# Peak of the keys through TensorE, key weights split earlier, and four smaller moves in a two-layer transformer kernel

## The chip, the cores and the metric

The kernel runs on one core of a Trainium2 chip, in one launch. The metric is the device time of that launch in microseconds; lower is better. Engines: PE is TensorE, DVE VectorE, ACT ScalarE, POOL GpSimd, SP SyncE (which only issues transfers).

## The reference

Two modulated blocks work on x, 4 batches of 1024 tokens of 256 numbers, in float32. Layer 0 is an attention over agents and an expert-choice network (48 experts, each takes 128 tokens and adds its result back). Layer 1, on which most of the change bears, is cut here to its core:

```python
def _softmax_kernel_feats(data, proj, is_query):
    data_dash = jnp.einsum('bnhd,md->bnhm', data * dn, proj)
    diag = jnp.sum(jnp.square(data), axis=-1, keepdims=True) * (dn * dn) / 2.0
    mx = jnp.max(data_dash, axis=-1, keepdims=True) if is_query else jnp.max(data_dash)
    return ratio * (jnp.exp(data_dash - diag - mx) + EPS_KERN)

# encoder: 16 heads of 64
qf, kf = feats(q, proj, True), feats(k, proj, False)
kv = jnp.einsum('bnhm,bnhd->bhmd', kf, v)
attn = jnp.einsum('bnhm,bhmd->bnhd', qf, kv) / jnp.einsum('bnhm,bhm->bnh', qf, kf.sum(1))[..., None]
out1 = _layernorm(x + attn @ Wo, ln1_g, ln1_b)
y = _layernorm(out1 + elu(out1 @ W1 + b1) @ W2 + b2, ln2_g, ln2_b)
# x = x + ga * y; then a second modulated layernorm and a network with
# hidden + (cos(theta) w_re + sin(theta) w_im) * w_im * sin(theta + 0.1 hidden) * 0.1
```

The maximum over all keys, `mx`, is one number for the whole tensor.

## The kernel before

The program is a row of stages: the front and the experts' choice, the experts (`expert_choice`, to 507 us), the keys (`performer_keys`, 513 to 870), the queries (`performer_queries`, to 1236), the networks (to 1643). Each stage is a block with one instruction stream per engine, written out by hand in the order in which it runs; engines wait for one another by semaphores. At the end of a block every engine drains and meets the others; then `clear_signals` drains again (L97), clears the semaphores and meets once more (L99).

In the key stage the 4096 tokens are 32 tiles of 128, in 8 groups (`NG`) of 4 tiles (`G`). A group is loaded from two partial sums that the experts scattered into DRAM (L1416, L1419); DVE adds them (`both_sums`, L1480), joins them to x, makes layernorm statistics and rows; PE turns the rows (`turn`, L1666); ACT writes the high part of the turned rows and DVE the low part (`turned_low`, L1504). Two projections follow for each tile, "key" and "dash", each of three products (high by high, low by high, high by low; L1344 to L1346), whose weights are split into high and low parts at the start of the stage (ACT L1648, DVE L1509). ACT squares the keys, DVE makes `k_half_diag`, the row peaks and the shifted dash (L1513, L1520, L1521). At a group's end DVE takes the peak of its four tiles (`k_tile_peak`, L1528), POOL reduces it over the partitions (L1448, L1449), and DVE derives the reference for the exponentials (`refer`, L1538 to L1543). ACT exponentiates; PE adds the outer products into `k_acc` (`sums`, L1685) and, by ones, the features' total (`total`, L1696). DVE takes `k_acc` and the total out (`add_sums`, L1554 to L1564).

All PE results but `k_acc` go through `k_ring`, two slots in PSUM. Use number u has slot u % 2, and before it PE waits until the use two earlier has been read:

```python
def take(u):
    if u >= 2:
        kind, i = order[u - 2]
        pe.wait_ge(freed[kind], i + 1)
freed = {"turn": turn_low, "key": squared, "dash": shifted, "total": total_used}
```

`key_ring_order` lists the uses: four times key and dash of the next group, then turn of the group after that, then total of this group.

In the query stage POOL adds a bias to all of x in four passes (L1818) after one gated product (L1814), while DVE normalises the queries (L1842 to L1862). In the networks DVE makes row vectors (L2544 to L2546) in the first item and the wave's constants (`wave_start`, L2517 to L2530) behind it, ahead of the statistics for `ff_rows` (L105), which ACT scales (L2277) for PE to turn (L2613).

## Time and profile before

| | |
|---|---|
| median of 3 runs | 1642.57 us (1641.53 to 1649.5) |
| profiled execution, its time | 1645.18 us |
| profiled execution, its span | 1643.5 us |
| PE busy, weight loads | 1479.6 us, 1219.5 us |
| DVE, ACT, POOL busy | 1167.2, 698.2, 536.0 us |
| mean granted TensorE clock | 0.939 |

The span runs from the first to the last instruction of the profiled execution; the device time has a little more around it. Times in rows count from the start of the span. A bracket at the end of a row is the time that the engine stood idle before the instruction, and what ended it.

### The profile page before, as it was taken

How to read it: one execution, taken by the hardware profiler on the slowest of the kernel's cores; microseconds unless marked ns; L12 is line 12 of the kernel's file. 1: busy time of each engine (PE TensorE's matmuls, PEld its weight loads, DVE VectorE, ACT ScalarE, POOL GpSimd, SP SyncE). 2: the span in 40 equal slices, each digit the busy share in tenths (PEclk: the TensorE clock that was granted, in tenths of full speed). 3: DMA queues.
4: the chain of work that ended last, by engine and by line, in shares of the span. 5: the costliest groups of instructions: out<-in, count | busy, mean ns of one | idle time of the engine just before them, and what ended most of it. 6: DMA issues, size and time to landing. Idle time of an engine off the chain costs nothing. (4 is left out here: it accounts for less than half of the span.)

```text
span 1643.5 us, 23406 instructions
## 1 busy us (share of the span) xinstructions
PE 1479.6 (90%) x8607; PEld 1219.5 (74%) x8607; DVE 1167.2 (71%) x2252; ACT 698.2 (42%) x1291; POOL 536.0 (33%) x520
## 2 busy tenths in 40 slices
PE   8876659999991899999986999999998999989997
PEld 6443549999991666666645788888887889979996
DVE  6665885774003678878638878787886888899995
ACT  2054125546552132222222333333345777767774
POOL 2412025555551022222314000000004555547666
PEclk8877669999995799999998999999999999999999
DMA  6544819999954011111013000000103100000001
GB/s 205 232 162 163 282 59 277 269 294 277 286 137 138 26 39 39 39 39 39 26 52 115 1 26 27 26 26 27 65 13 93 52 27 14 1 1 27 14 27 39
DMA packets 121777, 152.00 MB, mean 92 GB/s; under 512 B 13584, under 2 KB 89528, under 8 KB 120640
## 3 DMA queue, kind: packets, MB, share of 16 engines
q1 hardware_dynamic: 108448, 129.55, 24.0%
q0 software_dynamic: 9216, 12.59, 4.3%
q10 hardware_dynamic: 4000, 8.37, 1.4%
q8 instruction: 68, 1.11, 0.3%
q14 instruction: 45, 0.37, 0.1%
HBM read 116.10 MB, written 33.60 MB: 91 GB/s over the span
## 5 line engine op out<-in xcount | busy, mean ns | idle before, releaser
L2357 POOL TENSOR_TENSOR ff_hid_lo<-ff_hid,ff_hid_hi 128x512 fp32r<-128x512 f32 x128 | 174.3, 1365 | 159.1 <-ACT ff_hid_hi L2269 157.7
L1230 PE MATMUL h_ps<-xT,w 128*128 128x128 f32 x1536 | 203.9, 287 | 1.1 <-ACT xT L938 1.1
L1230 PEld LDWEIGHTS h_ps<-xT,w 128*128 128x128 f32 x1536 | 191.0, 199 | 9.5 <-issue 9.5
L2638 PE MATMUL ff_down<-ff_w_hi,ff_hid_hi 128*128 128x256 f32 x512 | 146.8, 287 | 7.6 <-POOL ff_hid_lo L2357 4.5
L2639 PE MATMUL ff_down<-ff_w_lo,ff_hid_hi 128*128 128x256 f32 x512 | 145.3, 284 | 0.0
L2640 PE MATMUL ff_down<-ff_w_hi,ff_hid_lo 128*128 128x256 f32 x512 | 145.2, 284 | 0.0
L1344 PE MATMUL k_ring<-w_hi,hT_hi 128*128 128x512 f32 x256 | 120.0, 469 | 10.7 <-DVE hT_lo L1504 6.4
L1685 PE MATMUL k_acc<-wide_rows,hk 128*128 128x512 f32 x256 | 119.7, 599 | 4.5 <-ACT wide_rows L1629 4.5
L1111 DVE TENSOR_TENSOR yT<-yT_ps,b2T 128x256 f32<-128x256 f32 x48 | 20.4, 425 | 140.4 <-PE yT_ps L1244 137.3
L1344 PE MATMUL q_ring<-w_hi,hT_hi 128*128 128x512 f32 x256 | 109.9, 429 | 9.9 <-PEq L99 6.8
L2044 PE MATMUL q_out_ps<-kv_sums,wide_rows 128*128 128x256 f32 x512 | 115.5, 379 | 0.0
L1620 ACT ACTIVATE k_squares<-k_ring 128x1024 f32<-128x1024 f32 x32 | 32.8, 1025 | 186.3 <-PE k_ring L1346 186.3
L2638 PEld LDWEIGHTS ff_down<-ff_w_hi,ff_hid_hi 128*128 128x128 f32 x512 | 98.2, 192 | 14.8 <-POOL ff_hid_lo L2357 6.8
L2624 PE MATMUL ff_ring<-ff_rowsT_hi,ff_w_hi 128*128 128x512 f32 x256 | 102.4, 400 | 4.8 <-DVE ff_hid L2449 2.8
L2044 PEld LDWEIGHTS q_out_ps<-kv_sums,wide_rows 128*128 128x128 f32 x512 | 96.3, 190 | 13.2
L116 POOL TENSOR_TENSOR key_totals<-key_totals,minus_half 128x4 f32<-128x4 f32 x2 | 3.9, 1952 | 313.3 <-DVE key_totals L111 313.3
L944 ACT ACTIVATE act_h<-h_ps,b1T 128x128 f32<-128x128 f32 x384 | 104.4, 393 | 1.4 <-PE h_ps L1230 1.4
L1345 PE MATMUL k_ring<-w_lo,hT_hi 128*128 128x512 f32 x256 | 103.1, 403 | 0.0
L1346 PE MATMUL k_ring<-w_hi,hT_lo 128*128 128x512 f32 x256 | 102.9, 402 | 0.0
L2625 PE MATMUL ff_ring<-ff_rowsT_lo,ff_w_hi 128*128 128x512 f32 x256 | 101.9, 398 | 0.0
L1345 PE MATMUL q_ring<-w_lo,hT_hi 128*128 128x512 f32 x256 | 101.8, 398 | 0.0
L1346 PE MATMUL q_ring<-w_hi,hT_lo 128*128 128x512 f32 x256 | 101.8, 398 | 0.0
(436 smaller groups left out, 3620.4 us busy)
## 6 DMA issues: line engine op xcount, KB each, us to landing
w<-in_L_ffn_W_dram SPq DMA_DIRECT2D x48, 1024.0 KB, 6.0
w<-in_L_ffn_W_dram SPq DMA_DIRECT2D x48, 256.0 KB, 7.8
expert_sum_dram<-f_zero SPq DMA_DIRECT2D x8, 1024.0 KB, 15.3
x<-in_L_attn_x_dram SPq DMA_DIRECT2D x4, 1024.0 KB, 13.2
h_dram<-hg SPq DMA_DIRECT2D x8, 512.0 KB, 2.9
hk<-expert_sum_dram SPq DMA_DIRECT2D x8, 512.0 KB, 4.5
hT_hi<-expert_sum_dram SPq DMA_DIRECT2D x8, 512.0 KB, 5.4
h_dram<-hk SPq DMA_DIRECT2D x8, 512.0 KB, 6.1
```

Of the source, the lines that this page charges most:

```text
L944: last = act.activation(act_h[:, e % 2, s * KD + c, :], h_ps[:, e % 2, s * KD + c, :], ACT.Gelu, bias=b1T[:, e * S + s, c:c + 1])
L1230: last = pe.matmul(h_ps[:, e % 2, s * KD + c, :], w1[:, e % RING, s, k, c::KD], xT[:, e % 2, k, :], start=(k == 0), stop=(k == KD - 1))
L1344: pe.matmul(out, x[0], w[0][:, cols], start=start, stop=False)
L1345: pe.matmul(out, x[0], w[1][:, cols], start=False, stop=False)
L1346: return pe.matmul(out, x[1], w[0][:, cols], start=False, stop=stop)
L1685: last = pe.matmul(acc[:, k, cols], hk[:, n % KV_RING, j, k * P:(k + 1) * P], dash[:, n % 2, j, cols], start=(j == 0), stop=(j == G - 1))
L2044: last = pe.matmul(out_ps[:, i % 2, 0:D], qnT[:, i % 2, c, :], kv_out(i // TB)[:, c, :], start=(c == 0), stop=(c == CH - 1))
L2357: pool.tensor_tensor(hid_lo[:, m % PARTS, :], hid[:, m % WHOLES, :], hid_hi[:, m % PARTS, :].bitcast(F32), ALU.subtract).then_inc(part_low, 1)
L2624: pe.matmul(slot(u), high[:, d, cols], x[n % 2][:, d, :], start=(d == 0), stop=False)
L2638: pe.matmul(into, hid_hi[:, m % PARTS, tile], high[:, c, :], start=(c == 0 and j % 2 == 0), stop=False)
L2639: pe.matmul(into, hid_hi[:, m % PARTS, tile], low[:, c, :], start=False, stop=False)
L2640: last = pe.matmul(into, hid_lo[:, m % PARTS, tile], high[:, c, :], start=False, stop=(c == CF - 1 and j % 2 == 1))
```

## The change

1. **Key weights.** Both weights of the key stage are loaded while the last experts run (SP, once the outputs of the first 43 and 45 experts are biased), and split there: the high parts on ACT after experts 44 and 46, the low parts on DVE at experts 45, 46 and 47. They lie at a fixed address; the slots of the ring of expert weights are rotated by three.
2. **First key group tile by tile.** SP loads four tiles of the first partial sum and ACT's queue four of the second. DVE sums, normalises and splits them one tile at a time, in between one another; PE turns each tile into `k_acc`; POOL makes four powers, then the sums of the second group (`group_sums(1)`).
3. **Peak through TensorE.** POOL's two instructions for the peak go. PE turns the column of peaks into a row (`peak_turn`), DVE reduces the row (`peak_of_row`), PE spreads the number over the partitions with ones (`spread_peak`), DVE copies the column and counts `peak_all`. The use "peak" joins the ring.
4. **No drain.** The experts' block ends without POOL's drain.
5. **x passes.** The bias passes over x become eight, each behind the normalisation (`normed`) of its four tiles; the gain of the second layernorm is gated on POOL there as well, instead of on DVE in the networks. The first queries' loads stand ahead of the vectors' on SP.
6. **Network constants.** The wave's constants, the elu bias and the row vectors are made on DVE at experts 32 to 35.
7. **Last group.** The features of its fourth tile go into the total by a second matmul pair instead of POOL's addition.

On PE, at the boundary between groups 2 and 3 of the key stage, counted from 0, (`k_ring` is the two-slot ring, `k_acc` the outer products, `hk` a group's rows, `k_all` the features' sum), before:

```order
L1685 MATMUL k_acc<-wide_rows,hk 128x512 x2
L1666 MATMUL k_ring<-ident,hk 128x128 x8
L1685 MATMUL k_acc<-wide_rows,hk 128x512 x4
L1696 MATMUL k_ring<-k_all,ones 128x512 x2
L1344 MATMUL k_ring<-w_hi,hT_hi 128x512
L1345 MATMUL k_ring<-w_lo,hT_hi 128x512
L1346 MATMUL k_ring<-w_hi,hT_lo 128x512
```

After:

```order
L1823 MATMUL k_ring<-ident,hk 128x128 x8
L1844 MATMUL k_acc<-wide_rows,hk 128x512 x4
L1855 MATMUL k_ring<-k_all,ones 128x512 x2
L1863 MATMUL k_ring<-ident,k_tile_peak 1x128
L1421 MATMUL k_ring<-w_hi_49,hT_hi 128x512
L1422 MATMUL k_ring<-w_lo_50,hT_hi 128x512
L1423 MATMUL k_ring<-w_hi_49,hT_lo 128x512
L1421 MATMUL k_ring<-w_hi_49,hT_hi 128x512
```

Between `total` (L1696, now L1855) and the next group's first key stands the peak's turn, L1863; in the ring, total is now two uses ahead of that key.

On DVE, at the same boundary (`k_row_peak` and `k_tile_peak` are peaks of rows and tiles, `kv_sums` and `key_totals` the sums that are kept), before:

```order
L1520 TENSOR_REDUCE k_row_peak<-k_ring 128x1
L1521 TENSOR_TENSOR wide_rows<-k_ring,k_half_diag 128x1024
L1528 TENSOR_REDUCE k_tile_peak<-k_row_peak 128x1
L1504 TENSOR_TENSOR hT_lo<-k_ring,hT_hi 128x1024
L1556 SCALAR_TENSOR_TENSOR kv_sums<-kv_sums,k_ratio,k_acc 128x1024 x2
L1564 SCALAR_TENSOR_TENSOR key_totals<-key_totals,k_ratio,k_ring 128x1024
L1538 COPY key_peak<-pool_max 128x1
L1543 TENSOR_SCALAR k_neg_peak<-key_peak 128x1
```

After:

```order
L1643 TENSOR_REDUCE k_row_peak<-k_ring 128x1
L1644 TENSOR_TENSOR wide_rows<-k_ring,k_half_diag 128x1024
L1649 TENSOR_REDUCE k_tile_peak<-k_row_peak 128x1
L1627 TENSOR_TENSOR hT_lo<-k_ring,hT_hi 128x1024
L1653 TENSOR_REDUCE k_peak_row<-k_ring 1x1
L1683 SCALAR_TENSOR_TENSOR kv_sums<-kv_sums,k_ratio,k_acc 128x1024 x2
L1691 SCALAR_TENSOR_TENSOR key_totals<-key_totals,k_ratio,k_ring 128x1024
L1659 COPY pool_max<-k_ring 128x1
L1665 COPY key_peak<-pool_max 128x1
L1670 TENSOR_SCALAR k_neg_peak<-key_peak 128x1
```

The reduce over the peak's row, L1653, stands ahead of the copies that free `k_acc` and the total (L1556 and L1564, now L1683 and L1691); the copy L1659 behind them takes the spread column.

The diff, cut to its core:

```diff
-            with nc.Block() as block:
+            with nc.Block(no_gpsimd_drain=True) as block:
...
+                    for i, weights in enumerate((a["L1_attn_Wk"].rearrange("(k p) h d -> p k (h d)", p=P), g.folded[0].rearrange("(k p) n -> p k n", p=P))):
+                        sp.wait_ge(y_biased, SPLIT_AT - 2 + 2 * i)
+                        sp.dma_start(g.key_raw[i][:], weights).then_inc(key_w_in[i], 16)
...
+                        if e == SPLIT_AT - 1:
+                            key_high(0)
+                        if e == SPLIT_AT + 1:
+                            key_high(1)
...
+                        if e == SPLIT_AT or e == SPLIT_AT + 1:
+                            key_low(0, e - SPLIT_AT)
+                        if e == E - 1:
+                            for k in range(KD):
+                                key_low(1, k)
...
+                        if e == CONSTS_AT:
+                            dve.wait_ge(cols_in, 16 * (3 + 2 * KD + 4))
+                            wave_angles()
+                        if e == CONSTS_AT + 1:
+                            wave_parts()
+                        if e == CONSTS_AT + 2:
+                            wave_offsets()
+                        if e == CONSTS_AT + 3:
+                            elu_rows()
...
-    order = [("turn", 0)]
+    order = []
     for n in range(-1, NG):
         for j in range(G):
             if n + 1 < NG:
@@ -1367,6 +1444,8 @@
             order.append(("turn", min(n + 2, NG)))
         if n >= 0:
             order.append(("total", n))
+        if n + 1 < NG:
+            order.append(("peak", n + 1))
...
+        peak_line = lambda n: slot(use["peak", n])[0:1, 0:P]
+        peak_column = lambda n: slot(use["peak", n])[:, P:P + 1]
+        freed = {"turn": turn_low, "key": squared, "dash": shifted, "total": total_used, "peak": peak_all}
...
-                def peak_of(n):
-                    pool.wait_ge(peak_part, n + 1)
-                    pool.tensor_tensor(g.pool_spare[:], tile_peak[:], tile_peak[:], ALU.add).then_inc(carried, 1)
-                    pool.partition_all_reduce(g.pool_max[:], tile_peak[:], P, bass.bass_isa.ReduceOp.max).then_inc(peak_all, 1)
+                def group_sums(n):
+                    h, x = hk[:, n], g.x[:, n * G:(n + 1) * G, :]
+                    pool.wait_ge(first_in[n], 16)
+                    pool.wait_ge(second_in[n], 16)
+                    pool.tensor_tensor(h, h, landing(n), ALU.add).then_inc(summed, 1)
+                    pool.wait_ge(summed, 1)
+                    pool.tensor_tensor(h, h, mod[:, 0:1, GB, :].to_broadcast([P, G, D]), ALU.mult).then_inc(summed, 1)
+                    pool.wait_ge(summed, 2)
+                    pool.tensor_tensor(x, x, h, ALU.add).then_inc(summed, 1)
...
+                def peak_of_row(n):
+                    dve.wait_ge(peak_turned, n + 1)
+                    dve.reduce_max(peak_row[:], peak_line(n), AX.X).then_inc(peak_rowed, 1)
...
-                    dve.wait_ge(peak_all, n + 1)
+                    dve.wait_ge(peak_spread, n + 1)
+                    v(dve.tensor_copy(g.pool_max[:], peak_column(n)))
+                    dve.sem_inc(peak_all, 1)
...
+                tile_sums(0)
+                tile_statistics(0)
+                tile_sums(1)
+                tile_rows(0)
+                tile_statistics(1)
+                tile_sums(2)
+                tile_turned_low(0)
+                tile_rows(1)
+                tile_statistics(2)
+                tile_sums(3)
+                tile_rows(2)
+                tile_turned_low(1)
+                tile_statistics(3)
+                diag(0)
+                shift(0)
+                tile_rows(3)
+                tile_turned_low(2)
...
+                    peak_of_row(n + 1)
...
+                        if n == NG - 1:
+                            last = pe.matmul(slot(u)[:, cols], g.ones[:], dash[:, n % 2, G - 1, cols], start=False, stop=True)
...
+                def peak_turn(n):
+                    pe.wait_ge(peak_part, n + 1)
+                    take(use["peak", n])
+                    pe.matmul(peak_line(n), tile_peak[:], g.ident[:], start=True, stop=True).then_inc(peak_turned, 1)
+
+                def spread_peak(n):
+                    pe.wait_ge(peak_rowed, n + 1)
+                    pe.matmul(peak_column(n), g.ones[0:1, :], peak_row[:], start=True, stop=True).then_inc(peak_spread, 1)
...
+                        if n >= 0 and j == 0:
+                            spread_peak(n)
+                        if n < 0 and j + 1 < G:
+                            tile_turn(j + 1)
...
+                    if n + 1 < NG:
+                        peak_turn(n + 1)
...
-                pool.wait_ge(ln2_b_in, 16 * B)
-                pool.tensor_tensor(mod[:, :, SA, :], mod[:, :, GA, :], mod[:, :, SA, :], ALU.mult).then_inc(x_shift, 1)
-                pool.wait_ge(x_shift, 1)
-                for b in range(B):
-                    x = g.x[:, b * TB:(b + 1) * TB, :]
-                    pool.tensor_tensor(x, x, mod[:, b:b + 1, SA, :].to_broadcast([P, TB, D]), ALU.add)
+                pool.wait_ge(ln2_in, 16 * 2 * B)
+                for i, s in enumerate((SA, CA)):
+                    pool.wait_ge(normed, i + 2)
+                    pool.tensor_tensor(mod[:, :, s, :], mod[:, :, GA, :], mod[:, :, s, :], ALU.mult).then_inc(ln2_gated, 1)
+                pool.wait_ge(ln2_gated, 1)
+                for n in range(NG):
+                    pool.wait_ge(normed, n + 4)
+                    x = g.x[:, n * G:(n + 1) * G, :]
+                    pool.tensor_tensor(x, x, mod[:, n // 2:n // 2 + 1, SA, :].to_broadcast([P, G, D]), ALU.add)
```

## Rows read from the trace of the kernel before

**Rows 1.** The page, part 1: busy us, share of the span, instructions of each engine.

```profile
PE 1479.6 (90%) x8607; PEld 1219.5 (74%) x8607; DVE 1167.2 (71%) x2252; ACT 698.2 (42%) x1291; POOL 536.0 (33%) x520
```

**Rows 2.** Stretches of the span: busy us of each engine (instructions), granted clock, DMA.

```profile
575.00:840.00 265.00, 265.00 (x960) 176.71 (x959) 200.78 (x249) 67.04 (x84) 59.89 (x40) 1.00 0.11 34
569.74:575.90 6.16, 6.16 (x15) 4.81 (x16) 0.31 (x2) 0.64 (x1) 0.38 (x1) 0.50 0.21 75
1331.54:1336.00 4.46, 4.46 (x28) 4.06 (x29) 4.10 (x14) 1.87 (x3) 1.44 (x3) 1.00 0.02 4
```

**Rows 3.** Timeline of all engines from 500 to 536 us, experts to keys.

```profile
513.37 0.38 SPq L1416 DMA_DIRECT2D hk<-expert_sum_dram  x1
...
518.54 1.23 DVE L1480 TENSOR_TENSOR hk<-hk,hT_hi 128x1024 f32<-128x1024 f32 x1 [18.53 <-DMA hT_hi<-expert_sum_dram]
...
529.33 4.48 DVE L1509 TENSOR_TENSOR w_lo<-wide_rows,w_hi 128x2048 fp32r<-128x2048 f32 x2
...
529.47 1.97 PE L1666 MATMUL k_ring<-ident,hk 128*128 128x128 f32 x8 [28.46 <-DVE hk L1499]
...
535.10 0.77 PE L1344 MATMUL k_ring<-w_hi,hT_hi 128*128 128x512 f32 x1 [3.66 <-DVE hT_lo L1504]
```

**Rows 4.** Timeline of PE from 565 to 571 us, second key group.

```profile
569.74 0.79 PE L1344 MATMUL k_ring<-w_hi,hT_hi 128*128 128x512 f32 x1 [2.77 <-DVE hT_lo L1504]
```

**Rows 5.** Timeline of all engines from 796 to 808 us, one group boundary.

```profile
801.26 1.88 PE L1696 MATMUL k_ring<-k_all,ones 128*128 128x512 f32 x4
...
801.47 2.47 DVE L1556 SCALAR_TENSOR_TENSOR kv_sums<-kv_sums,k_ratio,k_acc 128x1024 f32<-128x1024 f32 x2 [0.91 <-PE k_acc L1685]
...
802.58 0.79 PE L1344 MATMUL k_ring<-w_hi,hT_hi 128*128 128x512 f32 x1
...
803.86 1.27 DVE L1564 SCALAR_TENSOR_TENSOR modb<-modb,k_ratio,k_ring 128x1024 f32<-128x1024 f32 x1
...
805.16 0.38 POOL L1449 PARTITION_ALL_REDUCE pool_max<-k_tile_peak  x1 [6.44 <-issue]
```

**Rows 6.** Groups of DVE instructions by line: xcount, busy us, mean ns, idle before.

```profile
L1862 DVE SCALAR_TENSOR_TENSOR wide_rows<-wide_rows,q_inv 128x1024 f32<-128x1024 f32 x32 | 43.3, 1354 | 1.1
...
L1111 DVE TENSOR_TENSOR yT<-yT_ps,b2T 128x256 f32<-128x256 f32 x48 | 20.4, 425 | 140.4 <-PE yT_ps L1244 137.3 <-DVE lists L1003 2.9
...
L1848 DVE TENSOR_TENSOR q_shift<-q_top,q_half_diag 128x16 f32<-128x16 f32 x32 | 8.7, 271 | 1.1
...
L1042 DVE TENSOR_REDUCE edge_row<-order 16x1 f32<-16x128 f32 x3 | 0.8, 274 | 0.1
```

**Rows 7.** Timeline of all engines from 883 to 897 us, first queries.

```profile
885.45 2.63 DVE L1862 SCALAR_TENSOR_TENSOR wide_rows<-wide_rows,q_inv 128x1024 f32<-128x1024 f32 x1
887.08 15.36 POOL L1818 TENSOR_TENSOR x<-x,modb 128x2048 f32<-128x2048 f32 x3
...
890.37 2.10 DVE L1848 TENSOR_TENSOR q_shift<-q_top,q_half_diag 128x16 f32<-128x16 f32 x1
...
893.88 3.38 PE L2065 MATMUL q_ring<-wo,wide_rows 128*128 128x256 f32 x8 [5.67 <-DVE wide_rows L1851]
```

**Rows 8.** Timeline of all engines from 1262 to 1278 us, networks.

```profile
1262.07 1.79 DVE L2517 TENSOR_SCALAR ff_part<-ff_wav 128x8 f32<-128x8 f32 x1
...
1269.60 1.40 DVE L105 BATCH_NORM_STATS2 ff_st<-ff_rows 128x6 f32<-128x256 f32 x4
...
1277.50 0.90 PE L2613 MATMUL ff_ring<-ident,ff_rows 128*128 128x128 f32 x3 [6.08 <-ACT ff_rows L2277]
```

**Rows 9.** DMA issues: out<-in, queue, xcount, KB each, median us to landing.

```profile
hk<-expert_sum_dram SPq DMA_DIRECT2D x8, 512.0 KB, 4.5
...
lists<-logits_rows SPq DMA_DIRECT2D x24, 32.0 KB, 2.3
```

**Rows 10.** Instructions of line 845: duration ns min/median/max, first and last start.

```profile
L845 POOLq DRAIN  x1: 5242/5242/5242, 506.9 to 506.9; - x1
```

**Rows 11.** Instructions of line 97: the same columns.

```profile
L97 POOLq DRAIN  x5: 108/119/180, 94.2 to 1642.8; - x5
```

More of the change, by code:

```diff
@@ L596, with wave_tables @@
 FOLD_SLOT, ELU_SLOT, WAVE_SLOT = 3, 5, 7
+CONSTS_AT = 32
+B1, THETA, W_RE, W_IM, AMP, SINE, COSINE = range(7)
+TURN = 1.0 / (2.0 * 3.141592653589793)
+FULL = 6.283184
+STEP = 0.1 * TURN
+def wave_tables(g):
+    part = g.flip[:, 0:2 * CF].rearrange("p (i c) -> p i c", i=2)
+    return [part] + [g.flip[:, 2 * CF + i * CF * B:2 * CF + (i + 1) * CF * B].rearrange("p (c b) -> p c b", b=B) for i in range(3)]
 def expert_choice(nc, mk, g, a):
@@ new lines, in wave_parts @@
+                    def wave_parts():
+                        wav, (part, b1, offset, angle) = g.wav, wave_tables(g)
+                        for i, ahead in ((0, 0.0), (1, 0.25)):
+                            v(dve.tensor_scalar(part[:, i, :], wav[:, THETA, :], ahead, ROUND, ALU.add, ALU.add))
+                            v(dve.tensor_scalar(part[:, i, :], part[:, i, :], ROUND, ahead, ALU.subtract, ALU.subtract))
+                            v(dve.tensor_tensor(part[:, i, :], wav[:, THETA, :], part[:, i, :], ALU.subtract))
@@ L1402, in performer_keys @@
         own, next_in, rows_in = mk.sem("k_dve"), mk.sem("qw_in"), mk.sem("q_rows_in")
-        freed = {"turn": turn_low, "key": squared, "dash": shifted, "total": total_used}
+        peak_turned, peak_rowed, peak_spread = mk.sem("k_peak_turned"), mk.sem("k_peak_rowed"), mk.sem("k_peak_spread")
+        peak_row = t.sb("k_peak_row", [1, 1])
+        peak_line = lambda n: slot(use["peak", n])[0:1, 0:P]
+        peak_column = lambda n: slot(use["peak", n])[:, P:P + 1]
+        freed = {"turn": turn_low, "key": squared, "dash": shifted, "total": total_used, "peak": peak_all}
         with nc.Block() as block:
@@ L1457, in add_features @@
                     pool.tensor_tensor(k_all[:], e[:, 0, :], e[:, 1, :], ALU.add).then_inc(added, 1)
-                    for j in range(2, G):
+                    tiles = G if n < NG - 1 else G - 1
+                    for j in range(2, tiles):
                         pool.wait_ge(added, n * (G - 2) + j - 1)
                         pool.wait_ge(exp_done, n * G + j + 1)
-                        pool.tensor_tensor(k_all[:], k_all[:], e[:, j, :], ALU.add).then_inc(added if j < G - 1 else all_ready, 1)
-                power(0)
+                        pool.tensor_tensor(k_all[:], k_all[:], e[:, j, :], ALU.add).then_inc(added if j < tiles - 1 else all_ready, 1)
+                for j in range(G):
+                    tile_power(j)
+                group_sums(1)
                 power(1)
                 for n in range(NG):
-                    peak_of(n)
                     if n + 2 < NG:
@@ L1588, in _ @@
                         i = (n + 1) * G + j
[L1589 to L1592 removed]
+                        if i:
+                            diag(i)
+                            shift(i)
+                        if i == 1:
+                            tile_turned_low(3)
+                            v.mark(dve.tensor_reduce(f.h_sum[:, 0, :], first_sum[:].rearrange("p j k -> p k j"), AX.X, ALU.add))
+                        if n + 2 < NG:
+                            if n < 0 and j == 1:
+                                dve.wait_ge(summed, 3)
+                                statistics(1)
+                            elif n < 0 and j == 2:
+                                rows(1)
+                            elif n < 0:
+                                pass
+                            elif j == 0:
                                 both_sums(n + 2)
[L1594 removed]
+                            elif j == 1:
                                 join(n + 2)
                                 statistics(n + 2)
[L1597 removed]
+                            elif j == 2:
                                 rows(n + 2)
@@ L1629, in exps, with tile_turned_high @@
                         act.activation(e, e, ACT.Exp, bias=neg_peak[:]).then_inc(exp_done, 1)
-                act.wait_ge(w_in, 32)
-                for i in range(2):
-                    act.activation(w[i][0][:], raw[i], ACT.Copy).then_inc(w_high, 1)
-                turned_high(0)
+                def tile_turned_high(j):
+                    act.wait_ge(tile_turned, j + 1)
+                    for k in range(KD):
+                        last = act.activation(hT[0][:, 0, k, j * P:(j + 1) * P], first_turn[:, j, k], ACT.Copy, accum_out=first_sum[:, j, k:k + 1])
+                    last.then_inc(tile_high, 1)
+                for j in range(G):
+                    act.dma_start(first_landing[:, j, :], g.expert_sums[1][j * P:(j + 1) * P, :]).then_inc(tile_in[j], 16)
+                tile_turned_high(0)
                 for n in range(-1, NG):
@@ L1654, in take, with tile_turn @@
                         kind, i = order[u - 2]
-                        pe.wait_ge(freed[kind], i + 1)
+                        pe.wait_ge(freed[kind], i if kind == "turn" else i + 1)
+                def tile_turn(j):
+                    pe.wait_ge(tile_h, j + 1)
+                    for k in range(KD):
+                        last = pe.transpose(first_turn[:, j, k], hk[:, 0, j, k * P:(k + 1) * P], g.ident[:])
+                    last.then_inc(tile_turned, 1)
                 def turn(n):
@@ L2130, in performer @@
         f.sums = t.sb("kv_sums", [P, B, KD, HD])
-        f.w = [(t.sb(f"w_hi{i}", [P, KD, HD], F32R), t.sb(f"w_lo{i}", [P, KD, HD], F32R)) for i in range(2)]
+        t.sb("w_parts", [P, 4 * KD * HD])
+        f.w = g.key_w
         f.hT = (t.sb("hT_hi", [P, 2, KD, GT], F32R), t.sb("hT_lo", [P, 2, KD, GT], F32R))
```

202 lines of the change are left out of this document (107 added, 95 removed).

## The prediction

> **What bounds the kernel now.** I read the totals first: TensorE (PE) is busy 1479.6 of 1643.5 us, VectorE (DVE) 1167.2, GpSimd (POOL) 536.0 [rows 1]. So a change pays only where PE stands still or runs at the lower clock, and costs wherever it makes PE stand still. The table by stretches says where that is. From 575 to 840 us, groups 1 to 7 of the key stage, PE is busy 265.00 of 265.00 us at a granted clock of 1.00 (2.4 GHz), while DVE has work for 200.78 [rows 2]: there is nothing to win there, and a pause of PE is paid in full. After idle stretches of PE the granted clock is mostly 0.50 (1.2 GHz): I found five such windows behind waits of 2.8 to 6.1 us, from 3.40 to 6.80 us long, and one wait behind which it stayed at 1.00; one of the five stands here with that sixth [rows 2]. PE's work in them would have taken half as long, so they cost 3.0, 3.1 (the one shown, half of 6.16), 1.7, 1.7, 2.5 and 0 us, 2.0 in the mean.
>
> Next I looked for PE's gaps in the order of the program, with what released each. Between the experts and the keys PE idles 28.46 us: first load of the key stage at 513.37, DVE's first sum at 518.54, PE's transposes at 529.47. It waits 3.66 more for the low half of the activations, which DVE makes behind 4.48 us of weight splitting, so the first key matmul is at 535.10 [rows 3]; the second group's is at 569.74, behind 2.77 us of idling [rows 4]. In the queries PE waits 5.67 us for DVE [rows 7], in the networks 6.08 for `ff_rows` [rows 8].
>
> **The change, part by part.**
>
> *The key peak through TensorE.* The use "peak" is put between "total" and the next key in a ring of two slots. Before, the first key of a group had "turn" two uses ahead of it; now it has "total", and `take` makes PE wait until DVE has copied that total out. DVE also does `peak_of_row`, which waits for PE's `peak_turn` behind total, ahead of `add_sums` (both fences of order rows above). Behind the waiting key in PE's queue stand the spreading of the peak, and every dash and sum of the group; DVE waits for that spread, ScalarE (ACT) for DVE. I put the new order on the old clock [rows 5]. Total's matmuls begin at 801.26 and end at 803.14; the key began at 802.58, before DVE's two copies of `k_acc` (801.47, 2.47 us) and its copy of the total (803.86, 1.27 us) were through. Now the peak's matmul ends by about 803.2. The reduce over one row of 128 is not in the trace; the nearest row, over 16 rows of 128, takes 0.27 us [rows 6], and nothing bounds it below but 0. Then the two copies and the total's: 2.47 + 1.27, less the 0.08 by which they overlap in the rows, 3.66 us. The key starts at about 807.1, not 802.58: 4.5 us (4.2 to 5.0, without the reduce, and with 0.5 of signalling). The first dash then waits for the spreading matmul, at most one of total's four (0.47, [rows 5]), and a copy of one column, at most the 0.27 of the smallest rows shown: 0.4 (0.2 to 0.9 with signals). PE has then stood still for about 4 us, so the clock costs what it did after the gaps above, 2.0 (0 to 3.1). That is 6.9 us a boundary, at the six boundaries in which one group's total stands ahead of a next group that has its own (loop n = 1 to 6): **+41** (26 to 54). The all-reduce that goes away, 6.44 us from its issue [rows 5], released no idle PE in these groups and pays back nothing.
>
> *The first key group.* Four tiles are loaded by themselves, so DVE starts when 128 KB have landed, not 512. Between 2.3 us for 32 KB and 4.5 for 512 KB [rows 9] I take 3, so 516.4 for 518.54. To the first key lie three 128x256 passes (0.43 each, L1111 in [rows 6]), statistics of one tile (0.8: a quarter of the 1.40 at 1269.60 [rows 8] and three small instructions), the next tile's three passes, which cover POOL's power, two passes of rows, PE's two transposes (0.5, a quarter of 1.97 [rows 3]) and ACT's two copies, and a low half of 0.43 behind 2.1 us of other tiles' work: about 523.5 instead of 535.10. The weights' split no longer stands there. But the first group is then paced by DVE: 12 passes of 0.43, four statistics of 0.8, 12 more small passes, and 12 full passes of 1.2 [rows 3] for the four shifts, then statistics, rows and low half of group 1 (about 7), together 35 us, with 6 or 7 us of waiting for the other engines in turn. The second group's first key comes at about 560 rather than 569.74. ACT's split of the second weight beside the last experts may hold the last scatter by 0.7. Sum **-9** (-6.5; -11.6 if the first key's gain came through whole).
>
> *No drain.* At the end of the experts POOL's Drain at L845 takes 5242 ns [rows 10]. The edit removes this one; the Drain of the semaphore reset at L97 follows, 108 to 180 ns in all five places today [rows 11], but always behind another Drain. No row shows it as the first one behind an indirect scatter. The bounds are 0 and -5.2; I take **0**, since what L845 waited for is still there when L97 comes.
>
> *x passes.* POOL's passes over x start at 887.08, and beside them DVE's instructions are stretched: 2.63 us against a mean of 1.354 for L1862, 2.10 against 0.271 for L1848 [rows 6, 7]. The Trainium skill, page "SBUF — State Buffer", section "SBUF: two separate sides", says why: GpSimd and a DVE instruction with two SBUF inputs take one port pair by an exclusive lock, and "the other fully blocks". The stretched rows agree with that. These two alone lie ahead of the 5.67 us wait and make 3.1 of it. In eight pieces, each behind the normalisation of its tiles, the passes fall between instructions; I take 3.1, 1.1 of the later gap and 1.3 of clock: **-5.5** (-3.1; -8.7 if both gaps close).
>
> *Network constants.* From 1262.07 DVE works 6.7 us at the wave's constants (14 instructions, the first 1.79); then come the statistics of `ff_rows` (1269.60), for which PE waits 6.08 us until 1277.50 and runs on at half clock [rows 2, 8]. The constants now stand at experts 32 to 35, where DVE idles 140.4 us in all ahead of L1111 [rows 6]. At most 6.08 + 2.5; rows for the same wait will still be late by a little: **-7.5** (-4; -8.6).
>
> *The end of the keys.* The last group's fourth tile goes into total by matmul, +1.9 by the row of total [rows 5]; the query weights' split (4.5 as the earlier one, [rows 3]) moves ahead of the last sums, beside PE's work. Net **-1** (-2 to +2).
>
> Sum: 41 - 9 - 0 - 5.5 - 7.5 - 1 = +18. The profiled execution took 1645.18 us, 1.7 beyond its span, so it would take 1663; the median of the runs is 2.6 lower, 1642.57, and so the forecast is 1661.
>
> **Rivals.** (A) *The drain goes.* L97 stays at its 0.1 us; 5.2 less, 1656. For it: nothing in the rows makes the L97 Drain long. Against: it has never stood first. (B) *Pauses without clock loss.* 4.9 x 6 = 29, with the gains near their ends (-11, -8, -8, -1): 1644. For it the one gap at 1.00; against, five at half clock. (C) *The pause is absorbed*, the one that ends faster: DVE gets to the total sooner or later groups catch up, and only the gains stay, -23: 1620. It decides once a boundary costs under 23/6 = 3.8 us. Against it: PE has no idle time to catch up with [rows 2], and the copies alone take 3.66. (D) *POOL locks DVE in the first group.* `group_sums(1)`, three 128x1024 passes on POOL (2.6 each, half of a 128x2048 pass: 15.36 for three [rows 7]), beside a DVE that paces the group: some 6 or 7 us of the 9 lost, 1667. The row of 2.10 for 0.271 speaks for it; against it, many of DVE's passes there read PSUM. By the page's rule named above every DVE instruction with two SBUF inputs would wait for the whole pass, which is this rival in full, 1667.
>
> **How the numbers follow.** Forecast 0.45; A 0.20; B 0.12; C 0.10; D 0.13. The forecast's own range is 1652 to 1670, from its spread of pause and clock. B and C together hold 0.22, so the range runs from 1646, just above B, to 1674, above D with clock costs at their mean plus 1.1. A measurement of this kernel tells about 0.5% from no change, 8.2 us: the bounds are 1634.4 and 1650.8. Faster is C and the tail of the gains, 0.12; same is B and a tail, 0.14; slower the rest, 0.74.
>
> **What would show it.** Right: after each `peak_turn` in groups 2 to 7 a gap of some 4 us before the first key, released by DVE's copy of the total, with half clock behind it and a group period near 45 us for 38.6; first key near 523.5, second group near 560; Drain L97 of about 5 us at 507; the query gap under 3; no 6 us gap at `ff_rows`. Wrong: the first key of a group following total without idling, or the gap there shorter than 3.8 us with the clock at 1.00.

## The result and the profile after

The changed kernel takes 1661.86 us in the median of 4 runs (1660.56 to 1662.35), against 1642.13 of 4 for the kernel before: 1.010 of it, with a 95% interval of 1.0079 to 1.0121. The forecast was 1661 in a range of 1646 to 1674. In a second comparison, made later beside the experiments, it took 1669.15 against 1645.12, 1.0155 (1.0113 to 1.0198). The profiled execution has a span of 1660.6 us, 17.2 more than before.

The page's totals of the kernel after, to be held against [rows 1]; busy us of each engine, its share, its instructions:

```profile
PE 1496.5 (90%) x8643; PEld 1225.0 (74%) x8643; DVE 1156.1 (70%) x2287; ACT 699.0 (42%) x1303; POOL 537.0 (32%) x514
```

PE is busy for 17 us more and DVE for 11 less, on 36 and 35 instructions more. PE's 36 are the peak's turns and spreads and the last total's second pair, under 10 us; the rest is not broken down here.

Four stretches of the kernel after, the same view as [rows 2] (PE, PEld, DVE, ACT and POOL busy, then the granted clock, DMA):

```profile
575.00:840.00 265.00, 239.33 (x825) 156.31 (x823) 179.10 (x237) 51.86 (x70) 48.83 (x24) 0.94 0.11 34
603.64:610.46 6.82, 5.58 (x13) 4.00 (x14) 1.09 (x1) 0.09 (x1) 0.00 (x0) 0.50 0.27 95
835.74:839.16 3.42, 3.42 (x10) 2.64 (x9) 0.00 (x0) 0.00 (x0) 0.00 (x0) 0.50 0.00 0
905.07:925.00 19.93, 17.50 (x91) 14.75 (x92) 16.47 (x22) 5.89 (x8) 0.00 (x0) 1.00 0.76 252
```

Between 575 and 840 us PE was busy 265.00 of 265 at a clock of 1.00; now it is busy 239.33 at 0.94. The second row is the first of the windows at 0.50 (1.2 GHz) behind the six pauses, the third row the last of them, and the fourth the first two tiles of queries at 1.00.

One boundary of the kernel after, between groups 1 and 2 counted from 0, timeline of all engines; [rows 5] are the same place five boundaries later:

```profile
598.83 1.88 PE L1855 MATMUL k_ring<-k_all,ones 128*128 128x512 f32 x4
...
600.64 0.38 PE L1863 MATMUL k_ring<-ident,k_tile_peak 128*1 128x128 f32 x2
601.06 0.28 DVE L1653 TENSOR_REDUCE k_peak_row<-k_ring 1x1 f32<-1x128 f32 x1 [2.94 <-PE k_ring L1863]
601.27 2.33 DVE L1681 COPY kv_sums<-k_acc 128x1024 f32<-128x1024 f32 x2
603.53 1.20 DVE L1688 COPY key_totals<-k_ring 128x1024 f32<-128x1024 f32 x1
...
604.88 0.76 PE L1421 MATMUL k_ring<-w_hi,hT_hi 128*128 128x512 f32 x1 [3.86 <-DVE key_totals L1688]
...
610.26 0.46 PE L1867 MATMUL k_ring<-k_peak_row,ones 1*128 1x1 f32 x2
...
610.76 0.16 DVE L1659 COPY pool_max<-k_ring 128x1 f32<-128x1 f32 x1 [6.03 <-PE k_ring L1867]
...
611.12 0.47 PE L1421 MATMUL k_ring<-w_hi,hT_hi 128*128 128x512 f32 x1 [0.40 <-DVEq L1660]
```

It reads as the prediction's working does. Total runs from 598.83, the peak's turn stands behind it (600.64). DVE has idled 2.94 us for that turn, reduces its row in 0.28, then takes `k_acc` out in 2.33 and the total in 1.20. The first key starts when that copy is through (604.88, "DVE key_totals L1688" in the bracket), 3.86 us after PE's last matmul. The spreading matmul follows the key's twelve, DVE copies the column at 610.76, and the first dash (611.12) waits 0.40 us for that.

The start of the key stage, timeline of all engines, beside [rows 3], and the second group's first key beside [rows 4]:

```profile
507.65 2.36 POOL L923 DMA_INDIRECT expert_sum_dram<-y,slot  x1 [0.15 <-issue]
513.82 1.77 SPq L1511 DMA_DIRECT2D hk<-expert_sum_dram  x4
...
516.70 0.43 DVE L1596 TENSOR_TENSOR hk<-hk,wide_rows 128x256 f32<-128x256 f32 x1 [8.12 <-DMA wide_rows<-expert_sum_dram]
...
521.26 0.69 PE L1811 MATMUL k_acc<-ident,hk 128*128 128x128 f32 x2 [16.17 <-DVE hk L1607]
...
523.71 0.80 PE L1421 MATMUL k_ring<-w_hi,hT_hi 128*128 128x512 f32 x1 [1.76 <-DVE hT_lo L1612]
```

```profile
559.75 0.76 PE L1421 MATMUL k_ring<-w_hi,hT_hi 128*128 128x512 f32 x1 [0.82 <-DVE hT_lo L1627]
```

The last matmul of the experts ends at 505.09 here and at 501.01 before. From there the first key is 18.6 us away (34.1 before) and the second group's 54.7 (68.7 before).

The queries' first wait, all engines, beside [rows 7]; and the wait at `ff_rows` in the networks, PE alone, beside [rows 8]:

```profile
905.07 0.47 PE L1421 MATMUL q_ring<-w_hi,hT_hi 128*128 128x512 f32 x1 [2.35 <-PEq L99]
...
912.09 0.18 DVE L2028 TENSOR_TENSOR q_shift<-q_top,q_half_diag 128x16 f32<-128x16 f32 x1
...
917.45 1.23 DVE L2042 SCALAR_TENSOR_TENSOR wide_rows<-wide_rows,q_inv 128x1024 f32<-128x1024 f32 x1
...
922.55 0.67 PE L2245 MATMUL q_ring<-wo,wide_rows 128*128 128x256 f32 x2 [2.36 <-DVE wide_rows L2031]
```

```profile
1297.21 1.09 PE L2753 MATMUL ff_ring<-ident,ff_rows 128*128 128x128 f32 x8 [1.02 <-ACT ff_rows L2449]
```

L2028 (L1848 before) takes 0.18 us, not 2.10, and L2042 (L1862 before) 1.23, not 2.63; PE waits 2.36 instead of 5.67, and 1.02 instead of 6.08.

I cut both spans at the same matmuls (the first projection of the experts, the last of the experts, the first keys of groups 1 and 7 counted from 0, the first query, the first query of the second group of four tiles, the first of the last tile but one, the end), so that the differences add up to the whole:

| stretch | before, us | after, us | difference | forecast |
|---|---|---|---|---|
| up to the experts' first projection | 224.2 | 228.1 | +3.8 | 0 |
| experts | 276.8 | 277.0 | +0.2 | 0 |
| to the first key of group 1 | 68.7 | 54.7 | -14.1 | -9 |
| six boundaries, to the first key of group 7 | 232.8 | 275.5 | +42.7 | +41 |
| last group, to the first query | 67.7 | 69.8 | +2.1 | -1 |
| first group of queries | 50.4 | 40.1 | -10.3 | -5.5 |
| middle of the queries | 281.4 | 281.4 | 0.0 | 0 |
| end of the queries and the networks | 441.4 | 434.1 | -7.3 | -7.5 |
| sum | | | +17.2 | +18 |

### The profile page after: what moved, and what is told of

The parts are those of the page before. It is cut to its first block and busy times, and to the rows that moved or that the text cites. A ratio compares the mean times of both kernels' runs of the same rounds, so it can differ in the third digit from the quotient of the medians.

```text
span 1660.6 us, 23511 instructions
## 1 busy us (share of the span) xinstructions
PE 1496.5 (90%) x8643; PEld 1225.0 (74%) x8643; DVE 1156.1 (70%) x2287; ACT 699.0 (42%) x1303; POOL 537.0 (32%) x514
## 5 line engine op out<-in xcount | busy, mean ns | idle before, releaser
L1423 PE MATMUL k_ring<-w_hi,hT_lo 128*128 128x512 f32 x256 | 106.6, 416 | 0.0
L1422 PE MATMUL k_ring<-w_lo,hT_hi 128*128 128x512 f32 x256 | 106.5, 416 | 0.0
L2779 PEld LDWEIGHTS ff_down<-ff_w_lo,ff_hid_hi 128*128 128x128 f32 x512 | 97.8, 191 | 4.0
L2766 PE MATMUL ff_ring<-ff_rowsT_hi,ff_w_lo 128*128 128x512 f32 x256 | 100.6, 393 | 0.0
```

The lines of the kernel that those rows point to most:

```text
L1423: return pe.matmul(out, x[1], w[0][:, cols], start=False, stop=stop)
L2766: last = pe.matmul(slot(u), low[:, d, cols], x[n % 2][:, d, :], start=False, stop=(d == KD - 1))
L2779: pe.matmul(into, hid_hi[:, m % PARTS, tile], low[:, c, :], start=False, stop=False)
```

## The experiments

The theory to be tested was that the six pauses are made by the ring: the first key waits for the total to be copied out, and DVE comes to that copy behind the peak's row. The rival was that the round trip of the peak from PE to DVE and back costs this much wherever it stands. Each kernel is the changed one with one edit, unless it is said otherwise. Ratios are to the kernel before, run on the same chip; the changed kernel had 1.010 in one such comparison and 1.0155 in another, so differences of a few us are read from the stretches of the traces, not from these ratios.

**The peak ahead of total.**

```diff
+        if n + 1 < NG:
+            order.append(("peak", n + 1))
         if n >= 0:
             order.append(("total", n))
-        if n + 1 < NG:
-            order.append(("peak", n + 1))
...
-                        if n >= 0 and j == 0:
-                            spread_peak(n)
...
-                        for k in range(KD):
-                            sums(n, G - 1, k)
-                        total(n)
+                        sums(n, G - 1, 0)
                     if n + 1 < NG:
                         peak_turn(n + 1)
+                    if n >= 0:
+                        sums(n, G - 1, 1)
+                    if n + 1 < NG:
+                        spread_peak(n + 1)
+                    if n >= 0:
+                        total(n)
```

DVE copies the column at the end of `peak_of_row`, ahead of `add_sums` (not shown in the cut).

> The changed kernel with the peak's use placed ahead of total in the ring, the peak's turn and spread between and behind the last sums, and the column copied ahead of add_sums; nothing else differs. Ring theory (the six pauses come from the first key waiting for the total to be copied out, behind the peak's row on VectorE): no gap over 1 us ahead of the first key in groups 2 to 7, the 42.7 us of the six boundaries come back, about 1619 (1614 to 1625). Rival (the round trip of the peak from TensorE to VectorE and back is what costs, wherever it stands): PE still idles some 3 us at each boundary, 1640 or more.

It took 1621.86 us against 1646.64, 0.9873 (0.9813 to 0.9934). One boundary, all engines:

```profile
594.94 0.38 PE L1863 MATMUL k_ring<-ident,k_tile_peak 128*1 128x128 f32 x2
...
595.77 0.27 DVE L1653 TENSOR_REDUCE k_peak_row<-k_ring 1x1 f32<-1x128 f32 x1
...
597.16 0.38 PE L1867 MATMUL k_ring<-k_peak_row,ones 1*128 1x1 f32 x2
...
597.58 0.16 DVE L1655 COPY pool_max<-k_ring 128x1 f32<-128x1 f32 x1 [1.54 <-PE k_ring L1867]
...
598.89 0.79 PE L1421 MATMUL k_ring<-w_hi,hT_hi 128*128 128x512 f32 x1
```

The peak goes through PE between the last sums, and the first key (598.89) has no bracket: it waits for nothing. The six boundaries take 237.6 us, 38 less than in the changed kernel. The round trip alone does not cost what the pauses do.

**The peak on GpSimd again.**

```diff
-        if n + 1 < NG:
-            order.append(("peak", n + 1))
...
+                    peak_of(n)
                     if n + 2 < NG:
                         power(n + 2)
```

> The changed kernel with the peak on GpSimd again (all-reduce, no use in the ring), everything else as changed. Both theories expect the boundaries of the kernel before, 38.8 us a group, about 1619; the ring theory expects it within 3 us of the run with the peak ahead of total, the rival expects it to be far faster than that one.

It took 1619.36 us, 0.9825 (0.9778 to 0.9873), with 231.6 us for the six boundaries and 38.4 for a group, as before. Against the run above it is 6.0 us shorter there, 1.0 a boundary: that much the peak's own matmuls and waits cost when they stand well. This kernel keeps all of the change but the peak, and it is 27 us faster than the kernel before.

**add_sums first.**

```diff
                     if n >= 0:
+                        peak_of_row(n)
                         refer(n)
...
-                    peak_of_row(n + 1)
                 add_sums(NG - 1)
```

> The changed kernel with add_sums ahead of peak_of_row on VectorE; the ring's order stays, so the first key still waits for the total. Ring theory: the copies start about 2.1 us earlier, the gap ahead of the first key shrinks from 3.9 to 1.8 us; 13 us less if the lower clock behind it stays (1649), 25 less if a gap that short leaves the clock alone (1637). Rival: the peak's round trip starts later, so no gain, 1660 or more.

It took 1642.99 us in 10 runs, 0.9978 (0.9958 to 0.9997); the six boundaries take 254.6 us, 21 less than in the changed kernel. PE's row at the boundary shown above:

```profile
603.03 0.47 PE L1421 MATMUL k_ring<-w_hi,hT_hi 128*128 128x512 f32 x1 [1.64 <-DVE key_totals L1688]
```

The wait stays, with the same copy as its releaser, but is 1.64 us long instead of 3.86, because the copy comes earlier. The lower clock follows two of the six shorter gaps, not all: the groups take 41.7 us, and 43.1 where it does. So the 21 us lie between the two sums of the expectation, 13 and 25.

**The wait alone, on the kernel before.**

```diff
                     if i % G == 0:
                         pe.wait_ge(turn_low, n + 1)
+                    if kind == "key" and i % G == 0 and n >= 2:
+                        pe.wait_ge(total_used, n - 1)
```

> The kernel before with one line more: TensorE waits, ahead of the first key of groups 2 to 7, until the total of two groups back has been copied out. No peak on TensorE, nothing else. Ring theory: the wait alone makes the pause; by the rows of before the copy ends at 805.13 and the key began at 802.58, so some 2.2 us of idling at each of six boundaries, and with 0 to 2 us of lower clock 13 to 27 us slower than the kernel before. Rival (the round trip of the peak is what costs): within 3 us of before.

It took 1658.15 us against 1645.11, 1.0088 (1.0056 to 1.0121): 13 us for one wait in six places. Timeline at the first of them, DVE's copy of the total and the key behind it:

```profile
615.52 1.22 DVE L1561 COPY key_totals<-k_ring 128x1024 f32<-128x1024 f32 x1
...
616.84 0.47 PE L1344 MATMUL k_ring<-w_hi,hT_hi 128*128 128x512 f32 x1 [1.91 <-issue]
```

No peak goes through PE in this kernel, and PE idles 1.91 us all the same, until the copy is through; the six boundaries take 246.9 us, 14.0 more than in the kernel before.

**The pause filled.**

```diff
+                    if 0 <= n < NG - 2:
+                        warm(slot(use["peak", n + 1])[:, 512:1024], 15)
```

`warm` issues matmuls of 128x512 from the key weights.

> The changed kernel with 15 more matmuls of 128x512 on TensorE in each of the six pauses, into a part of the ring that nobody reads (their results are not used): about 3.4 of the 3.9 us are filled, the waits stay. If the lower clock behind the pause is a price of its own (2.0 us a boundary in the prediction, on top of the pause): the granted clock stays at 1.00 and each boundary falls by 2 to 3.4 us, 12 to 20 in all, against the changed kernel of this job. If the pause alone makes the 7 us: no change.

It took 1652.57 us in 10 runs, 1.0059 (1.0035 to 1.0083), 17 us less than the changed kernel in the same comparison. The first key at the same boundary, and the stretch over all six (columns as above):

```profile
600.62 0.47 PE L1421 MATMUL k_ring<-w_hi,hT_hi 128*128 128x512 f32 x1 [0.19 <-DVE key_totals L1688]
```

```profile
559.00:862.00 303.00, 295.84 (x1084) 195.27 (x1082) 204.52 (x266) 67.71 (x84) 56.01 (x27) 1.00 0.11 34
```

The key still waits for the total's copy, the clock stays at 1.00, and the six boundaries take 264.6 us, 10.9 less. The last of the six windows at 0.50 (835.74) stands behind the first key of group 7, and so in the next stretch, up to the first query: that takes 68.0 us here and 69.8 in the changed kernel. So the clock is a price of its own, 12.7 us in all or 2.1 a boundary, at the lower end of the 12 to 20 expected.

**The drain back.**

```diff
-            with nc.Block(no_gpsimd_drain=True) as block:
+            with nc.Block() as block:
```

> The changed kernel with GpSimd's drain at the end of the experts' block again. If the 5.2 us of the Drain are saved by leaving it out: 1667, and a Drain of 5 us again ahead of the one at L97. If the time is paid elsewhere (the step of the prediction that priced it at nothing): 1662, no difference.

It took 1673.5 us, 1.0165 (1.0121 to 1.0209). POOL's Drains in this kernel, at the block's end and at the reset (ns min/median/max, first and last start):

```profile
L862 POOLq DRAIN  x1: 5256/5256/5256, 511.0 to 511.0; - x1
```

```profile
L97 POOLq DRAIN  x5: 121/125/192, 97.3 to 1666.7; - x5
```

And the one at the reset in the changed kernel, where it stands first behind the scatter:

```profile
L97 POOLq DRAIN  x5: 121/125/188, 99.5 to 1660.0; - x5
```

The 5.26 us are there with the drain and nowhere without it: the reset's Drain takes at most 188 ns in the changed kernel, in all five places. With the drain back, the first key stands 24.0 us behind the experts' last matmul instead of 18.6.

**The x passes at once.**

```diff
-                    pool.wait_ge(normed, i + 2)
...
-                    pool.wait_ge(normed, n + 4)
```

> The changed kernel with the x passes and their gates no longer held until a normalisation is through: eight passes of 128x1024 on GpSimd one after the other as soon as the vectors are in. If the prediction's step is right (passes beside VectorE's two-input instructions stretch them), the stretch from the first query to the third group's first projection, 40.1 us now and 50.4 before, becomes 43 to 46 and the kernel is 3 to 6 us slower. Rival (what the queries gained came from the shorter gap ahead of them and the clock it left alone): no more than 1 us.

It took 1665.57 us, 1.0122 (1.0083 to 1.0162). DVE and PE beside GpSimd's passes, which run from 928.07:

```profile
930.69 2.08 DVE L2026 TENSOR_TENSOR q_shift<-q_top,q_half_diag 128x16 f32<-128x16 f32 x1
...
934.08 0.50 PE L1421 MATMUL q_ring<-w_hi,hT_hi 128*128 128x512 f32 x1 [3.81 <-DVE wide_rows L2029]
...
935.15 3.33 DVE L2036 SCALAR_TENSOR_TENSOR wide_rows<-wide_rows,key_totals 128x1024 f32<-128x1024 f32 x1
```

L2026 is the 0.18 us instruction of the queries (2.08 here), L2036 one of 1.23 (3.33 here), and PE's next gap is 3.81 us, 1.91 in the changed kernel. The stretch up to the second group of queries (the expectation calls it the third) takes 43.6 us, 3.5 more than with the passes held. The ratio alone couldn't have told: it lies between the two of the changed kernel.

**Group 1 summed on VectorE.**

```diff
-                group_sums(1)
...
-                                dve.wait_ge(summed, 3)
+                                both_sums(1)
+                                join(1)
                                 statistics(1)
```

> The changed kernel with the three passes that sum group 1 on VectorE instead of GpSimd. If GpSimd's passes hold VectorE's two-input instructions up in the first group (2.24 and 2.47 us for two rows of 0.48 beside them), their 3.75 us go and VectorE's own three passes, 3.7, come: the second group's first key stays within 1 us of 54.7 us behind the experts' last matmul. If they hold nothing up that matters, it comes 3 to 4 us later.

It took 1666.46 us, 1.0129 (1.0089 to 1.0168), and the second group's first key comes 56.6 us behind the experts, 1.9 later than in the changed kernel: between the two expectations. What the passes do to DVE is plain in the changed kernel, all engines:

```profile
534.81 2.39 POOL L1543 TENSOR_TENSOR hk<-hk,modb 128x1024 f32<-128x1024 f32 x1
535.24 2.24 DVE L1606 SCALAR_TENSOR_TENSOR hk<-x,k_mv,modb 128x256 f32<-128x256 f32 x1
...
537.28 2.43 POOL L1545 TENSOR_TENSOR x<-x,hk 128x1024 f32<-128x1024 f32 x1
...
537.52 2.47 DVE L1607 SCALAR_TENSOR_TENSOR hk<-hk,k_rstd,modb 128x256 f32<-128x256 f32 x1
...
540.38 0.50 PE L1421 MATMUL k_ring<-w_hi,hT_hi 128*128 128x512 f32 x1 [1.90 <-DVE hT_lo L1612]
```

Two instructions of 0.48 us take 2.24 and 2.47 while GpSimd's passes run, 3.75 us in all, and PE waits 1.90 for their tile. With the sums on DVE those 3.75 go, but DVE's own passes then stand in PE's way elsewhere:

```profile
555.07 0.77 PE L1421 MATMUL k_ring<-w_hi,hT_hi 128*128 128x512 f32 x1 [5.82 <-DVE wide_rows L1643]
```

So the hold-up is real, and moving the passes to DVE doesn't pay; whether later passes on GpSimd would was not tried.

**The wave's constants back.**

```diff
+                    if n == 0:
+                        wave_start()
```

> The changed kernel with the wave's 14 instructions on VectorE in the networks again, behind the first item. By the prediction's step TensorE's gap at the rows of item 2 returns (some 6 us and 2.5 at half clock) and the kernel is 5 to 8 us slower. Rival (the row vectors, 4.1 us, or the run-to-run spread of the networks made that gain): 0 to 3 us slower.

It took 1670.13 us (1662.99 to 1679.79), 1.0162 (1.0103 to 1.0222), too wide to tell 3 us from 7. The gap itself tells, PE alone:

```profile
1303.22 1.97 PE L2770 MATMUL ff_ring<-ident,ff_rows 128*128 128x128 f32 x8 [3.29 <-ACT ff_rows L2445]
```

It is 3.29 us, not the 6.08 of [rows 8], against 1.02 without the constants. In the run with the wait alone, whose networks are those of the kernel before, it is 3.29 too. From the start of the networks' 160th matmul to that of the 320th it takes 29.8 and 30.0 us in these two kernels, 27.0 in the ten executions without the constants, and 33.5 in the profile of the kernel before. The constants are worth 3 us, the upper end of the rival's 0 to 3; what made the gap of that one execution longer stays open.

**The changed kernel again.**

> The changed kernel as it is, once more, beside the kernel before: 1.008 to 1.012 of it. The stretch ahead of the experts, 224.2 us in the profile of before and 228.1 after with the same instructions, should come out anywhere between 224 and 232, if that difference is one of executions.

Its ratio was 1.0155, above what was expected. The stretch ahead of the experts took 230.2 us; over the thirteen profiles of this study it lies between 223.1 and 231.9, with the same instructions in it. The boundaries took 275.5 us again.

**The peak on GpSimd, with waits of PE filled.**

```diff
+                warm(slot(1)[:, 0:512], 16)
                 tile_turn(0)
...
+                        pe.wait_ge(tile_low, G)
+                        warm(acc[:, 0, 0:512], 13)
...
+                        take(use["turn", NG])
+                        for _ in range(28):
+                            pe.matmul(slot(use["turn", NG])[:, 0:P], g.ones[:], g.ident[:], start=True, stop=True)
```

> The kernel with the peak on GpSimd again and the rest as changed, with unused matmuls in three waits of TensorE: 16 of 128x512 ahead of the first tile of the keys, 13 ahead of the second group, 28 of 128x128 ahead of the last group's sums. If the clock follows what TensorE did before, the 20.5 us at half clock at the start of the keys, the 3.4 at the second group and the 6.8 at the last sums run at 1.00: 5 to 9 us less than without them, 0.976 to 0.979 of the kernel before. If VectorE paces the first group whatever the clock: 2 to 4 us less.

It took 1614.48 us against 1645.12, 0.9839 (0.9787 to 0.9892), short of the 0.976 to 0.979 of the first expectation, and no better a ratio than the 0.9825 of the kernel without the filling, in another comparison. Stretches up to the first key and on to the second group's, filled:

```profile
510.95:520.87 9.92, 6.46 (x18) 4.65 (x18) 6.51 (x21) 0.63 (x4) 1.35 (x2) 0.77 0.67 211
520.87:555.86 34.99, 29.51 (x124) 22.70 (x124) 30.92 (x51) 6.92 (x20) 9.63 (x7) 0.95 0.19 61
```

And without the filling: the window at half clock, and first key to second group's first key:

```profile
509.02:529.49 20.47, 6.35 (x17) 4.70 (x17) 10.15 (x31) 0.76 (x5) 3.40 (x4) 0.50 0.38 109
523.83:560.02 36.19, 27.59 (x111) 21.15 (x111) 30.90 (x51) 6.92 (x20) 9.62 (x7) 0.92 0.19 59
```

The clock rises within the filled wait, to 0.77 in the mean, and the first group then runs at 0.95 instead of 0.92. It takes 35.0 us instead of 36.2, only 1.2 less; DVE is busy for 30.9 in both, which fits a group that DVE paces. From the experts' last matmul to the first query the filled kernel takes 348.5 us, the other 352.3: 3.8 less, within the 2 to 4 of the second expectation. Both are faster than the kernel before and the changed one.

## Why the prediction was right, and where it was not

**The boundaries** (forecast +41, measured +42.7) are settled. The wait alone makes a pause on the kernel before, an earlier copy shortens it, another order of the ring removes it. The experiments also split the price, each step by the six boundaries' sums: from the peak on GpSimd (231.6) to the peak well placed (237.6) 6.0 us for its own matmuls and waits; on to the filled pause (264.6) 27.0 for standing still; on to the changed kernel (275.5) 10.9 for the clock.

The prediction cut the price otherwise. It had 4.5 x 6 = 27 for the later key; by the rows the key starts 6.05 us behind the first matmul of total (598.83 to 604.88), where it was 1.32 (801.26 to 802.58), and over the six boundaries that is 28.9 more. It had 0.4 x 6 = 2.4 for the dash behind the spread; what is left of the 33.0 up to the filled pause is 4.1. The wait itself is 0.40 us, as forecast; the spreading matmul takes PE's time besides. It had 2.0 x 6 = 12 for the clock, and 10.9 fall into this stretch, 1.8 into the next. So the terms held here, and not only their sum.

**The drain** is the step that failed: "I take 0, since what L845 waited for is still there when L97 comes". It is not: the edit saves 5.2 us, as rival A had it. Without the drain the reset's Drain stays at 0.2 us. The first group's own term was right: -14.1 with the drain's 5.2 in it leaves -8.9 for the -9, and with the drain back the second group's first key comes 59.9 us behind the experts instead of 68.7, 8.8 less. That the first key stands at 523.71 for 523.5 and the second group's at 559.75 for 560 is partly luck: the experts ended 4.1 us later than before, and the drain gave 5.2 back. With the drain back the first key comes 24.0 us behind the experts, where the prediction's times make it 22.5.

**Rival D**, POOL locking DVE, happened to 3.75 us, inside the first group's sum. By the lock that the prediction quoted from the Trainium skill, page "SBUF — State Buffer", section "SBUF: two separate sides", the loser blocks fully; the rows of 2.24 and 2.47 us for 0.48, and those of 2.08 and 3.33 with the passes at once, agree with that. The hold-up cost less than the 6 or 7 us of the rival in full.

**The queries** gained 10.3 where 5.5 was forecast, and only a part of it is the passes': 3.5 us by the run with the passes at once. Another part is the clock: before, PE came out of 6.83 us of idling at half clock, and now out of 2.35 us at 1.00 (the fourth of the stretches above). That the moved split of the weights made the difference is likely, but no run tested it alone. And 5.0 is a matter of the one execution: with the same instructions, the kernel with the wait alone took 45.4 us for this group, not 50.4. That leaves 1.8 for the clock and all else. The rows show what decided. In the kernel before, POOL's gated product began ahead of DVE's instruction, the one of 2.63 us in [rows 7]:

```profile
884.65 2.35 POOL L1814 TENSOR_TENSOR modb<-modb 128x1024 f32<-128x1024 f32 x1 [26.73 <-DMA modb<-in_L_attn_ln_b_dram]
```

With the wait alone it began 0.62 us behind that instruction, which kept its 1.22 us, and POOL's took longer:

```profile
904.01 1.22 DVE L1864 SCALAR_TENSOR_TENSOR wide_rows<-wide_rows,q_inv 128x1024 f32<-128x1024 f32 x1
904.63 2.83 POOL L1816 TENSOR_TENSOR modb<-modb 128x1024 f32<-128x1024 f32 x1 [26.35 <-DMA modb<-in_L_attn_ln_b_dram]
...
909.11 2.52 PE L2067 MATMUL q_ring<-wo,wide_rows 128*128 128x256 f32 x8 [2.34 <-DVE wide_rows L1853]
```

PE's wait is 2.34 us there, as short as the 2.36 of the changed kernel. So the 3.1 us that the prediction took from this wait of 5.67 hung on which instructions came first in one execution.

**The networks** agree (-7.3 for -7.5) by chance. The constants were priced from one execution's gap of 6.08 us and are worth 3.

**The end of the keys** came out at +2.1 instead of -1. With the peak on GpSimd the same stretch takes 66.1 us, 1.6 less than before; so the edits of this step gave what was forecast, and the peak's way through PE took 3.7. The clock took 1.8 of it, by the filled pause (68.0): the last window at half clock falls into this stretch. PE also idles longer ahead of the last group's sums, 5.30 us for the 4.32 with the peak on GpSimd (4.52 before), all engines:

```profile
881.94 2.93 PE L1844 MATMUL k_acc<-wide_rows,hk 128*128 128x512 f32 x3 [5.30 <-ACT wide_rows L1774]
```

The 6.8 us at half clock behind that wait are there with the peak on GpSimd too.

Not forecast at all were 3.8 us ahead of the experts, where nothing changed and executions differ by up to 9. In the sum the drain and the queries (-10) stand against this stretch and the end of the keys (+7): the total was closer than its terms.

## What to carry to other kernels

In a ring of buffers, a new use shifts what every later use waits for; write down, for each use, what is read out two places earlier and when, before adding one. An idle stretch of TensorE costs its length and often the slow clock behind it, and a stage in which it is busy without a gap pays both in full. And size a term from several executions where a wait depends on how two engines' instructions happen to fall: the gap of one profile (6.08 us here) can be twice what the edit is worth (3).

## What the runs showed of the hardware

- GpSimd's drain at the end of a block took 5.24 and 5.26 us where an indirect scatter was the last thing before it; the Drain instruction of the reset, first behind the same scatter, took at most 0.19.
- Turning one column of 128 numbers into a row takes PE two matmuls, 0.38 us together, and spreading one number 0.38 to 0.46; the reduce over one row of 128 on DVE takes 0.28.
- The granted clock stays at 1.00 through a wait of PE that is filled with matmuls whose results nobody uses (303 us with six such waits); with the waits left empty it falls to 0.50 behind each of them, for 3.4 or 6.8 us.
- With shorter gaps the clock fell behind some and not behind others: behind two of three gaps of 1.82 us and none of three of 1.64 with the sums first, behind two of three of 2.09 and none of three of 1.91 with the wait alone.
- Where GpSimd's pass over 128x1024 began first, DVE's instructions with two inputs in SBUF took 2.08 to 3.33 us, for 0.18 to 1.23 alone; one that began 0.62 us ahead of the pass kept its 1.22.
